# A new order of the engines' calls in a two-layer cross-attention and mixture-of-experts kernel

### What is the reference?

```python
x = x + xattn0(layernorm(x), ctx, bias_16_heads, mask)      # x: 4 x 512 x 128, ctx: 4 x 77 x 128, 16 heads of 8
x = x + ffn0(layernorm(x), w_router, wi, wo)                # 8 experts, top 2, capacity 64, hidden 512, gelu
x = x + xattn1(layernorm(x), ctx, attn_mask, pad_mask)
x = x + ffn1(layernorm(x), gate_w, gate_b, expert_w, expert_b)  # 10 gates, top 2, 8 experts of 128 x 128, linear

# attention:  softmax(q k^T * scale + bias or mask) v, then Wo
# ffn0: dispatch the tokens of a group of 256 to 8 x 64 slots, gelu(ein @ wi) @ wo per expert, combine
# ffn1: every token through all 8 experts, weighted by the normalised top-2 gates, of which the 2 last have no expert
```

### Which lines change?

The functions are the same and each is called as often with the same arguments. What changes is the order of the calls on POOL, ACT, PE and DVE; the order of the transfers stays. One wait is added: `turn_weights` now stands ahead of `turn_ctx` and so waits itself for the identity matrix. The diff below is cut to the beginnings of POOL and PE, the stretch of ACT from the first GELU to the last, and the stretch of PE around the last experts of layer 0; the rest of the program is rearranged in the same manner.

```diff
--- before.py
+++ after.py
@@ -455,119 +455,119 @@
                                 r_p[:, i, 0:NE].unsqueeze(2).broadcast_to([P, NE, CAP]),
                                 ALU.mult).then_inc(s["m_C"], 1)
 
+            block_rows()
+            identity()
             numbers()
-            identity()
-            block_rows()
             identity_bf16()
+            triangles()
             a_rstd(0)
             head_rows()
+            block_keys(0, 0, "k_kb")
             mask_out(0, 0)
-            block_keys(0, 0, "k_kb")
+            mask_out(0, 1)
             shift(0, 0)
-            mask_out(0, 1)
+            block_keys(1, 0, "k_kb")
+            a_rstd(1)
+            residual_bias(0, 0)
             shift(0, 1)
-            block_keys(1, 0, "k_kb")
             shift(0, 2)
-            residual_bias(0, 0)
-            a_rstd(1)
+            a_rstd(2)
+            shift(0, 3)
+            block_keys(0, 1, "k_kb1")
             mask_out(1, 0)
-            shift(0, 3)
+            block_keys(2, 0, "k_kb")
+            block_keys(1, 1, "k_kb1")
             mask_out(1, 1)
-            block_keys(0, 1, "k_kb1")
-            triangles()
+            a_rstd(3)
             shift(1, 0)
-            block_keys(2, 0, "k_kb")
...
             gelu(0, 0)
             gelu(0, 1)
             gelu(0, 2)
             gelu(0, 3)
             softmax_exp(2, 0)
-            gelu(0, 4)
-            f_xTcopy(1)
-            gelu(0, 5)
             copy_eo(0, 0)
             copy_PT(2, 0, 0)
-            route_exp("m_route", ROUTE0, 2, "m_exp", NE, 1)
+            f_xTcopy(1)
             copy_PT(2, 0, 1)
             softmax_exp(2, 1)
-            gelu(0, 6)
+            gelu(0, 4)
             copy_eo(0, 1)
-            copy_eo(0, 2)
-            gelu(0, 7)
+            gelu(0, 5)
+            route_exp("m_route", ROUTE0, 2, "m_exp", NE, 1)
             copy_PT(2, 1, 0)
             copy_PT(2, 1, 1)
+            softmax_exp(2, 2)
+            copy_eo(0, 2)
+            gelu(0, 6)
+            copy_PT(2, 2, 0)
+            copy_PT(2, 2, 1)
+            gelu(0, 7)
+            a_xTcopy(3)
+            softmax_exp(2, 3)
+            copy_PT(2, 3, 0)
+            copy_PT(2, 3, 1)
             copy_eo(0, 3)
-            softmax_exp(2, 2)
-            copy_PT(2, 2, 0)
-            a_xTcopy(3)
+            softmax_exp(3, 0)
             copy_ein(1, 0)
-            copy_PT(2, 2, 1)
-            softmax_exp(2, 3)
             copy_ein(1, 1)
+            copy_PT(3, 0, 0)
+            copy_PT(3, 0, 1)
             copy_CT(1, 0)
+            softmax_exp(3, 1)
             copy_CT(1, 1)
+            f_xTcopy(2)
             copy_CT(1, 2)
             copy_CT(1, 3)
-            copy_PT(2, 3, 0)
-            copy_PT(2, 3, 1)
             gelu(1, 0)
             gelu(1, 1)
-            gelu(1, 2)
-            copy_eo(1, 0)
-            gelu(1, 3)
-            gelu(1, 4)
-            f_xTcopy(2)
-            gelu(1, 5)
-            softmax_exp(3, 0)
-            copy_eo(1, 1)
-            route_exp("m_route", ROUTE0, 2, "m_exp", NE, 2)
-            softmax_exp(3, 1)
-            copy_PT(3, 0, 0)
-            copy_PT(3, 0, 1)
-            copy_eo(1, 2)
-            gelu(1, 6)
-            gelu(1, 7)
-            copy_eo(1, 3)
             copy_PT(3, 1, 0)
             copy_PT(3, 1, 1)
+            a_xTcopy(4)
+            copy_eo(1, 0)
+            gelu(1, 2)
+            gelu(1, 3)
+            route_exp("m_route", ROUTE0, 2, "m_exp", NE, 2)
+            gelu(1, 4)
+            copy_eo(1, 1)
+            gelu(1, 5)
             softmax_exp(3, 2)
+            gelu(1, 6)
+            copy_eo(1, 2)
+            copy_PT(3, 2, 0)
+            copy_PT(3, 2, 1)
+            gelu(1, 7)
+            softmax_exp(3, 3)
+            copy_eo(1, 3)
+            copy_PT(3, 3, 0)
+            copy_PT(3, 3, 1)
             copy_ein(2, 0)
             copy_ein(2, 1)
             copy_CT(2, 0)
-            copy_PT(3, 2, 0)
-            copy_PT(3, 2, 1)
+            softmax_exp(4, 0)
             copy_CT(2, 1)
-            softmax_exp(3, 3)
-            a_xTcopy(4)
             copy_CT(2, 2)
+            copy_PT(4, 0, 0)
+            copy_PT(4, 0, 1)
             copy_CT(2, 3)
-            copy_PT(3, 3, 0)
-            copy_PT(3, 3, 1)
+            softmax_exp(4, 1)
             gelu(2, 0)
+            f_xTcopy(3)
             gelu(2, 1)
             gelu(2, 2)
-            gelu(2, 3)
-            gelu(2, 4)
-            copy_eo(2, 0)
-            gelu(2, 5)
-            f_xTcopy(3)
-            softmax_exp(4, 0)
-            copy_eo(2, 1)
-            route_exp("m_route", ROUTE0, 2, "m_exp", NE, 3)
-            gelu(2, 6)
-            copy_PT(4, 0, 0)
-            copy_eo(2, 2)
-            copy_PT(4, 0, 1)
-            gelu(2, 7)
-            softmax_exp(4, 1)
             copy_PT(4, 1, 0)
             copy_PT(4, 1, 1)
-            copy_eo(2, 3)
+            gelu(2, 3)
+            copy_eo(2, 0)
+            route_exp("m_route", ROUTE0, 2, "m_exp", NE, 3)
             softmax_exp(4, 2)
+            gelu(2, 4)
+            copy_eo(2, 1)
+            gelu(2, 5)
+            gelu(2, 6)
             copy_PT(4, 2, 0)
             copy_PT(4, 2, 1)
+            copy_eo(2, 2)
+            gelu(2, 7)
+            copy_eo(2, 3)
+            softmax_exp(4, 3)
+            a_xTcopy(5)
+            copy_PT(4, 3, 0)
+            copy_PT(4, 3, 1)
             copy_ein(3, 0)
             copy_ein(3, 1)
-            softmax_exp(4, 3)
-            a_xTcopy(5)
             copy_CT(3, 0)
             copy_CT(3, 1)
-            copy_PT(4, 3, 0)
             copy_CT(3, 2)
-            copy_PT(4, 3, 1)
             copy_CT(3, 3)
             gelu(3, 0)
             gelu(3, 1)
             gelu(3, 2)
+            softmax_exp(5, 0)
             gelu(3, 3)
-            copy_eo(3, 0)
-            gelu(3, 4)
-            f_xTcopy(4)
-            gelu(3, 5)
-            softmax_exp(5, 0)
-            softmax_exp(5, 1)
-            route_exp("n_route", ROUTE1, 3, "n_exp", NG, 0)
-            copy_eo(3, 1)
             copy_PT(5, 0, 0)
             copy_PT(5, 0, 1)
+            f_xTcopy(4)
+            softmax_exp(5, 1)
+            copy_eo(3, 0)
+            copy_PT(5, 1, 0)
+            copy_PT(5, 1, 1)
+            route_exp("n_route", ROUTE1, 3, "n_exp", NG, 0)
+            softmax_exp(5, 2)
+            a_xTcopy(6)
+            gelu(3, 4)
+            copy_eo(3, 1)
+            gelu(3, 5)
+            copy_PT(5, 2, 0)
+            copy_PT(5, 2, 1)
+            softmax_exp(5, 3)
             gelu(3, 6)
+            copy_PT(5, 3, 0)
+            copy_PT(5, 3, 1)
             copy_eo(3, 2)
             gelu(3, 7)
             copy_eo(3, 3)
...
             scale_experts(6, 2)
             f_xTcopy(7)
@@ -911,6 +911,8 @@
                 pe.wait_ge(s[ok], 16 * len(ns))
                 if copied > 0:
                     pe.wait_ge(s["k_ws"], copied)
+                else:
+                    pe.wait_ge(s["c_idn"], 1)
                 for k, n in enumerate(ns):
                     last = te.transpose(HBK[:, k * D:(k + 1) * D], W[:, n, :], ident[:])
                 last.then_inc(s["k_w"], 1)
@@ -1211,305 +1213,305 @@
                               ew_s[:, 4 * n:4 * n + 4, :].rearrange("p e d -> p (e d)"),
                               start=True, stop=True).then_inc(s["n_eo"], 1)
 
+            turn_weights((0, 1), "ld_wa", 0)
             turn_ctx()
-            turn_weights((0, 1), "ld_wa", 0)
             a_xTr(0)
             keys(0)
             query(0, 0)
+            turn_weights((2, 3, 6), "ld_wb", 1)
             attn_scores(0, 0, 0)
-            turn_weights((2, 3, 6), "ld_wb", 1)
             attn_scores(0, 1, 0)
+            turn_weights((4, 5, 7), "ld_wc", 3)
+            values(0)
             value_bias(0)
-            values(0)
-            turn_weights((4, 5, 7), "ld_wc", 3)
             turn(0, 0, 0)
+            value_bias(1)
             turn(0, 0, 1)
             keys(1)
+            turn_gate()
             attn_scores(0, 2, 0)
-            values(1)
+            a_xTr(1)
...
             up(3, 0)
-            attn_scores(5, 0, 1)
-            weigh_values(4, 3)
+            project(4, 3, 1)
             up(3, 1)
+            up(3, 2)
             attn_scores(5, 1, 1)
-            up(3, 2)
-            project(4, 3, 1)
             up(3, 3)
             down(3, 0)
-            up(3, 4)
-            f_xTr(4)
-            up(3, 5)
-            down(3, 1)
-            logits1(4)
-            up(3, 6)
             turn(5, 0, 0)
             turn(5, 0, 1)
+            f_xTr(4)
+            up(3, 4)
+            attn_scores(5, 2, 1)
+            weigh_values(5, 0)
+            logits1(4)
+            turn(5, 1, 0)
+            turn(5, 1, 1)
+            down(3, 1)
+            a_xTr(6)
+            project(5, 0, 1)
+            attn_scores(5, 3, 1)
+            weigh_values(5, 1)
+            query(6, 1)
+            up(3, 5)
+            turn(5, 2, 0)
```

(291 more changed lines are left out.)

423 lines of the change are left out of this document (172 added, 251 removed).

### What did one profiled run look like?

How to read it: one execution, slowest core, us unless ns; L and a number is a source line. 1 busy time by engine, 2 the same in 40 slices (tenths; PEclk the granted TensorE clock), 3 DMA queues, 4 the chain that set the end, 5 groups by cost and what they waited for, 6 DMA issues and landing times.

```text
span 371.0 us, 8972 instructions
## 1 busy us (share of the span) xinstructions
PE 318.2 (86%) x3628; PEld 237.4 (64%) x3633; DVE 261.1 (70%) x639; ACT 173.2 (47%) x321; POOL 183.1 (49%) x197
## 2 busy tenths in 40 slices
PE   3789767899999999999999999999787987798771
PEld 2468465577888778778788778885444653556420
DVE  4669665977596396852679566667779689986762
ACT  3144313375844827349285464735341363346331
POOL 7356283785708357163364714155362266624515
PEclk9999977999999999999999999999976699689995
DMA  7994970050504000000000000000000000000000
GB/s 191 256 374 107 333 213 2 2 145 3 138 10 113 27 2 2 3 2 2 2 3 2 2 2 2 3 0 2 3 0 31 0 3 0 30 2 3 0 28 28
DMA packets 26427, 19.15 MB, mean 52 GB/s; under 512 B 1973, under 2 KB 24339, under 8 KB 26387
## 3 DMA queue, kind: packets, MB, share of 16 engines
q1 hardware_dynamic: 26387, 18.59, 17.3%
HBM read 17.53 MB, written 1.05 MB: 50 GB/s over the span
## 4 chain that ended last, share of the span: by engine, by line
PE 50%; DVE 25%; issue 10%; ACT 7%; POOL 6%; DMA 1%; POOLq 0%; DVEq 0%; ACTq 0%
PE PB L1046 9%; DVE SC L1640 6%; PE HBK L1135 6%; PE SP L1027 5%; PE SP L1008 4%; PE EBK L1150 4%; POOL SC L408 4%; DVE mx L1642 3%; ACT PT L632 3%; DVE acc L1847 3%; DVE rc L1647 3%; PE HBK L1210 2%; PE SP L1012 2%; PE HBK L1158 2%; PE EBK L1210 2%
## 5 line engine op out<-in xcount | busy, mean ns | idle before, releaser
L408 POOL TENSOR_TENSOR SC<-SC,mx 128x1232 f32<-128x1232 f32 x32 | 74.0, 2313 | 98.9 <-DVE mx L1642 98.8
L632 ACT COPY PT<-SP 128x512 f32<-128x512 f32 (+1 forms) x96 | 44.5, 526 | 44.5 <-PE SP L1027 38.4
L624 ACT ACTIVATE SC<-SC 128x1232 f32<-128x1232 f32 x32 | 39.4, 1234 | 26.8 <-POOL SC L408 26.7
L1027 PE MATMUL SP<-ident,SC 128*128 128x128 f32 x320 | 47.2, 292 | 4.6 <-ACT SC L624 4.0
L1642 DVE TENSOR_REDUCE mx<-SC 128x16 f32<-128x1232 f32 x32 | 46.0, 1436 | 1.1
L1027 PEld LDWEIGHTS SP<-ident,SC 128*128 128x128 f32 x320 | 39.1, 151 | 10.8 <-ACT SC L624 6.2
L1647 DVE RECIPROCAL rc<-PB 128x128 f32<-128x128 f32 x32 | 30.5, 954 | 21.0 <-PE PB L1046 20.7
L1135 PE MATMUL HBK<-ein,wi_s 128*128 128x128 f32 x256 | 36.1, 284 | 2.1 <-ACT hT L653 2.1
L1135 PEld LDWEIGHTS HBK<-ein,wi_s 128*128 128x128 f32 x256 | 31.1, 191 | 7.5 <-ACT hT L653 4.9
L1008 PE MATMUL SP<-KB,qT 32*128 32x308 f32 x256 | 28.8, 512 | 8.1 <-DVE SC L1640 4.3
L1046 PE MATMUL PB<-PT,VB 128*32 128x128 f32 x768 | 30.1, 294 | 5.7 <-ACT PT L632 4.9
(11 more groups left out here) (188 smaller groups left out, 569.7 us busy)
## 6 DMA issues: line engine op xcount, KB each, us to landing
BI<-in_fside_Bx16xSxS SPq DMA_DIRECT2D x8, 1232.0 KB, 6.6
wi_s<-in_L_ffn_wi SPq DMA_DIRECT2D x1, 2048.0 KB, 8.9
X<-in_x SPq DMA_DIRECT2D x4, 256.0 KB, 4.3
out<-acc SPq DMA_DIRECT2D x3, 256.0 KB, 2.2
MI<-in_mask_BxSxS_ik SPq DMA_DIRECT2D x8, 77.0 KB, 5.0
ew_s<-in_L_ffn_expert_w SPq DMA_DIRECT2D x1, 512.0 KB, 4.1
out<-acc SPq DMA_DIRECT2D x2, 128.0 KB, 1.7
ctxn<-in_ctx SPq DMA_DIRECT2D x1, 154.0 KB
```

The lines of the kernel that those rows point to most:

```text
L408: g.tensor_tensor(S4, S4, m4, ALU.subtract).then_inc(s["shifted"], 1)
L624: sc.activation(S3, S3, ACT.Exp).then_inc(s["probs"], 1)
L632: sc.copy(PT[:, c0:c1, :].rearrange("p c t -> p (c t)"), SP[:, n, 0:(c1 - c0) * P]).then_inc(s["PTs"], 1)
L1027: last = te.transpose(SP[:, n, (c - c0) * P:(c - c0 + 1) * P], SC[i % 2][:, c * P:(c + 1) * P], ident[:])
```

### What were the times without the change?

| | |
|---|---|
| Time, median of 3 runs | 375.06 us (374.32 to 375.06) |
| Span of the profiled execution | 371.0 us |
| PE busy | 318.2 us (86%) |
| DVE busy | 261.1 us (70%) |
| POOL busy | 183.1 us (49%) |
| ACT busy | 173.2 us (47%) |
| Chain that ended last | PE 50%, DVE 25%, issue 10%, ACT 7%, POOL 6% |

### What was expected?

The prediction took the kernel as bound by two engines in turn, TensorE from 210 to 240 us and VectorE late, shared by attention and layer 1's gating. Sum: 375.06 - 7.2 + 2 = about 369.9 us, between 361 and 378 us.

### Faster or slower?

The edit saved 0.65% of the run time.

| | before | after |
|---|---|---|
| Time, median of 10 runs | 374.95 us (372.81 to 375.91) | 371.85 us (370.58 to 373.72) |
| Ratio of the runs | | 0.9935 (95% interval 0.9911 to 0.9958) |
| Span of the profiled execution | 371.0 us | 371.4 us |
| DVE busy | 261.1 us | 279.4 us |
| ACT busy | 173.2 us | 181.5 us |

The new order is faster by 0.65%, 2.4 us by the ratio and 3.1 us by the medians. The two profiled executions don't show it, since the ten executions of either kernel spread over 3.1 us. The one after took 373.2 us, 1.8 us more than its span of 371.4 us and 1.3 us more than its median. By the same 1.8 us the profiled execution before, with its span of 371.0 us, took some 372.8 us (an estimate), 2 us less than its median. The traces are read here for where time went inside, the medians for how much.

The account below looks back on a forecast made before the run.

Parts of the forecast that it names:

- Late stage: From 270 to 330 us, about three attention tiles move ahead of layer 0's last expert matmuls; a third of 21.8 us returns, 7.2 us.
- The middle: TensorE is busy 29.23 of 30 us from 210 to 240 us, so an order can win little; no term of its own.
- Table loads: On ScalarE, 24 exponential/GELU changes instead of 18, 1.28 us each, add 7.7 us; a quarter reaches TensorE, 2 us.
- The start: `triangles()` ahead of the first inverse deviation, second layer's weights ahead of first values; with the first 60 us, counted as nothing.

### Why was the prediction right in direction and wrong in size?

The forecast was 369.9 us, 5.2 us less than before, in a range of 361 to 378 us. The kernel took 371.85 us and became 2.4 us faster by the ratio of the runs, 3.1 us by the medians: the right direction, inside the range, but about half of the gain. That it lies inside the range owes something to luck: a late gain a little above the one forecast met a loss in the middle that the forecast didn't have.

**The main cause of the measured outcome.** The new order by itself is much better, and VectorE's waits for GpSimd take nearly all of it back. Small VectorE instructions of the chains, nearly all with two inputs in SBUF, and those of the layer norms are held until a running GpSimd instruction ends: of the 56 over 0.45 us in the two traces, 53 end 0.03 to 0.09 us behind one. With the routing chains' comparisons, products and sums, and the layer norms' subtract-and-scale, replaced in both orders by reductions with one input (the small ones took 0.19 us beside a GpSimd instruction of 2.25 us), the old order took 368.5 us and the new one 342.0 us, a gain of 26.4 us. With the real instructions the gain was 2.4 to 3.1 us. The difference is some 23 us. The traces show the waits: VectorE's busy time in the same 639 instructions rose from 261.1 to 279.4 us, and the time above the shortest of each group in the chains and layer norms from 14.7 to 37.4 us. The new order puts more of the chains beside GpSimd's 2.25 us shifts and beside its splitting of the normalised input. The comparisons of 0.19 us then take up to 2.25 us and end 0.05 us behind the GpSimd instruction, each step of a chain waits for the one before, and VectorE, which runs in order, keeps the attention tiles waiting too.

**Late stage, 7.2 us expected from attention tiles moved ahead of the last experts.** This gain was to come back as shorter idle time and a higher clock of TensorE. Right in kind and nearly in size: the old order up to 210 us with the new one behind it took 365.5 us, ratio 0.9782, which is 8.2 us. From 270 to 330 us TensorE's work rose from 48.6 to 51.7 us and its granted clock from 0.73 and 0.84 to 0.89 and 0.92. The tiles were not moved alone, so the 8.2 us belong to all of the order behind 210 us. VectorE was not relieved in these 60 us: it is busy for 54.1 us there, 50.4 before.

**The middle, taken as full and so as unchanged except for table loads.** This is the step that failed: the sum had no term for VectorE waiting for GpSimd. I read TensorE's 29.23 of 30 busy us from 210 to 240 us as a reason why an order can win little; it can still lose, and TensorE has 26.6 us there now. From 90 to 210 us its busy time fell from 116.3 to 112.9 us while VectorE's rose from 80.6 to 88.6 us; with the replaced instructions the same order has TensorE busy for 119.3 of these 120 us. In time, the new order in front of 210 us takes 5.8 of the 8.2 us back. The mechanism could be read from the trace of before: the instruction `r_p<-r_e,r_r` had a mean of 514 ns over its four executions on 128x40, beside 198 ns for the comparison after it, and one of them ended at 319.72 us, 0.05 us behind a shift of GpSimd that ended at 319.67. I priced every instruction at its mean and asked only how often and where it stands, not what stands beside it on another engine.

**Table loads, 2 us expected.** The count was right (18 changes before, 24 after, as the traces show), the price was not: with the GELU replaced by an identity, which removes all of them, both orders came to a ratio of 0.9976 to the kernel before, with 1 within both intervals, and the new order became no better against the old. At 1.28 us each, the six more loads cost nothing that could be measured.

**The start, counted as nothing.** Not confirmed. The first residual is written at 36.9 us, 6.5 us later than before, but the order that keeps the old start up to 90 us and is new behind it took 375.9 us, 4.0 us more than the new one. So the new start isn't the loss. How much of these 4 us comes from the break where the two orders meet and how much is a value of the new start was not separated.

**What stays open.** The layer norms and the routing chains were replaced together. By the traces the time above the shortest grew by 10 us in the first and by 15 us in the second (and fell by 2 us in `slots`); which of them weighs more on the end was not run. With the replacement the new order's granted clock stayed at 1.00 from 270 to 330 us, where the old order had 0.89; how much of the 26.4 us is due to this clock, and whether the other numbers that TensorE then multiplies have a part in it, is open too. With the GELU replaced by an identity the new order showed no gain at all, though VectorE's time above the shortest is there as before, 36.5 against 15.3 us, and this has no explanation here.

### What carries over to other kernels?

When calls are put in another order, compare VectorE's busy time with the count of its instructions unchanged: if it rises, look for instructions whose mean is far above their shortest, and for a GpSimd instruction that ends just before them. A search over orders that gives each instruction a fixed duration can't see this cost. Chains of small VectorE instructions with two SBUF inputs are best kept away from long GpSimd instructions, or given a form with one input where there is one (the reductions here only stand in for the real work), and a new order is worth trying in parts: here its last part alone was worth 2.2%, and the whole 0.65%.

### What did the runs show of the hardware?

- A VectorE instruction of 0.19 us with two SBUF inputs took up to 2.25 us beside a GpSimd instruction of that length, and the layer norm's single-input `tensor_scalar` on 128x128 took up to 2.38 us against a median of 0.34 us. Reductions of the same data took 0.18 to 0.19 us beside a shift, and the 128x1232 addition with one input from PSUM and one from SBUF took 1.38 to 1.44 us in all its executions, 13 of which began while GpSimd was running in the new kernel.
- What the waits cost at the end depends on the order. Taking them away was worth 6 to 7 us in the old order, where they were 14.7 us, and 30 us in the new one, where they were 37.4 us, although VectorE was busy for only 75% of the span. With the old order up to 90 us and the new one behind they were 31.9 us, less than in the new kernel, and the time was 4 us longer: the time doesn't follow them alone.
- A change between exponential and GELU showed 1.28 us of load and no more: in the kernel before a GELU ends at 230.60 us, the load starts at 230.62 us, and the exponential at 231.91 us. Each of the 42 loads between the two in both traces starts 0.02 us behind the activation ahead of it, and most of the activations that follow start 0.01 us behind the load. The Trainium skill, page "ScalarE: Activation LUTs", section "What ACT_TABLE_LOAD costs", has 1283 ns for the load, which the traces agree with, and about 1380 ns of drain beside it, which they don't show here.
